# Loading the first V and storing y through two queues, half of the partitions each

**Profiler page.** How to read it: one execution, slowest core, us unless ns; L and a number is a source line. 1 busy time by engine, 2 the same in 40 slices (tenths; PEclk the granted TensorE clock), 3 DMA queues, 4 the chain that set the end, 5 groups by cost and what they waited for, 6 DMA issues and landing times.

```text
span 511.8 us, 7549 instructions
## 1 busy us (share of the span) xinstructions
PE 332.0 (65%) x3133; PEld 312.9 (61%) x3133; DVE 420.8 (82%) x587; ACT 7.9 (2%) x13; POOL 29.7 (6%) x58
## 2 busy tenths in 40 slices
PE   1447766466864658756467764667756568665786
PEld 0347766466764647756466764667755568655786
DVE  8999978788787879878789787879878789787887
ACT  1000000000000000000000000000000000000004
POOL 2000100000000000100000000000000000030000
PEclk9988878799787888878799787888787997878899
DMA  9999999999999999999999999999999999999995
GB/s 234 247 215 212 249 215 248 215 246 216 215 249 217 247 215 216 250 225 247 215 240 225 219 251 215 247 215 215 247 215 249 215 220 242 217 247 217 211 212 113
DMA packets 7974, 115.49 MB, mean 226 GB/s; under 512 B 1024, under 2 KB 1184, under 8 KB 3744
## 3 DMA queue, kind: packets, MB, share of 16 engines
q0 software_dynamic: 7680, 114.38, 99.1%
q1 hardware_dynamic: 288, 1.04, 0.6%
HBM read 217.81 MB, written 0.00 MB: 426 GB/s over the span
## 4 chain that ended last, share of the span: by engine, by line
DMA 56%; PE 20%; issue 15%; another core or an unknown queue 5%; DVE 3%; POOL 1%; POOLq 0%; DVEq 0%
DMA x_all<-x_main 56%; PE acc L451 20%; DVE top_bits L327 1%; POOL x_all L246 1%; POOL v_in L237 1%; DVE xv L380 0%; DVE top_bits L376 0%; DVE top_bits L370 0%; DVE y_sb L388 0%; DVE xv L386 0%; DVE top_of_row L400 0%; DVE row_wide L410 0%; POOLq L244 0%; DVE row_wide L404 0%
## 5 line engine op out<-in xcount | busy, mean ns | idle before, releaser
L451 PE MATMUL acc<-w_bf,x_all 128*128 128x198 bf16 x3072 | 324.9, 277 | 165.8 <-DMA x_all<-x_main 165.8
L451 PEld LDWEIGHTS acc<-w_bf,x_all 128*128 128x128 bf16 x3072 | 307.7, 110 | 183.6 <-issue 125.2
L327 DVE TENSOR_TENSOR top_bits<-top_bits,x_all 128x2048 uint16<-128x2048 uint16 x192 | 235.1, 1225 | 82.0 <-DMA x_all<-x_main 76.3
L303 DVE TENSOR_REDUCE v_sum<-v_sq 128x12 f32<-128x768 f32 (+1 forms) x33 | 30.9, 936 | 0.0
L310 DVE TENSOR_TENSOR w_bf<-v_rest,w_bf 128x768 bf16<-128x768 f32 x32 | 30.7, 959 | 0.0
L301 DVE TENSOR_TENSOR v_rest<-v_in,w_bf 128x768 f32<-128x768 f32 x30 | 28.5, 951 | 0.0
L299 DVE TENSOR_TENSOR v_sq<-v_in 128x768 f32<-128x768 f32 x30 | 28.5, 951 | 0.0
L246 POOL DMA_DIRECT2D x_all<-x_main x31 | 17.4, 561 | 170.0 <-PE acc L451 140.7
L237 POOL DMA_DIRECT2D v_in<-v_groups x15 | 8.0, 532 | 239.1 <-DVE w_bf L318 239.1
L305 DVE CAST w_bf<-v_rest 128x768 bf16<-128x768 f32 x32 | 17.8, 555 | 0.0
L298 DVE CAST w_bf<-v_in 128x768 bf16<-128x768 f32 x30 | 16.6, 554 | 0.0
(11 more groups left out here) (45 smaller groups left out, 32.7 us busy)
## 6 DMA issues: line engine op xcount, KB each, us to landing
x_all<-x_main POOLq DMA_DIRECT2D x31, 3072.0 KB, 49.1
v_in<-v_groups POOLq DMA_DIRECT2D x15, 780.0 KB, 34.0
x_all<-x_main POOLq DMA_DIRECT2D x1, 2048.0 KB, 45.1
x_all<-x_main POOLq DMA_DIRECT2D x1, 1024.0 KB, 49.4
v_first<-v_start SPq DMA_DIRECT2D x1, 1007.5 KB, 4.9
x_tail<-x_lead POOLq DMA_DIRECT2D x1, 512.0 KB, 51.1
x_tail<-x_mid POOLq DMA_DIRECT2D x1, 512.0 KB, 53.1
x_tail<-x_mid POOLq DMA_DIRECT2D x2, 256.0 KB, 54.0
```

The lines of the kernel that those rows point to most:

```text
L303: nc.vector.reduce_sum(v_sum[:, 0:n], sq, AX_X).then_inc(step, 1)
L327: nc.vector.tensor_tensor(top_bits[:, :], top_bits[:, :], x_sub(s % SLOTS, k).bitcast(U16), ALU.max).then_inc(x_checked, 1)
L451: mm = nc.tensor.matmul(block_of(q), x[:, n * P:(n + 1) * P], w, start=False, stop=False, skip_group_check=True)
```

**Old kernel.**

- median of 3 runs: 513.57 us
- the profiled execution's own time: 513.67 us
- its span: 511.8 us
- mean granted clock of TensorE: 0.848
- VectorE busy: 420.8 us (82%)
- TensorE busy: 332.0 us (65%)
- ScalarE busy: 7.9 us (2%)
- DMA moved: 115.49 MB, mean 226 GB/s

**Reference program.**

```python
xf = x.astype(V.dtype)                    # x: (1024, 50000) int32, V: (50000, 64) f32
xv = xf @ V
sum_sq = jnp.sum(xv * xv, axis=-1)
sq_sum = xf @ jnp.sum(V * V, axis=-1)
second_order = 0.5 * (sum_sq - sq_sum)
linear = g_bias + xf @ bias               # bias: (50000, 1), g_bias: a scalar
y = linear + second_order[:, None]        # (1024, 1)
```

**Patch.** The first V and y are each moved by two transfers instead of one: partitions 0 to 63 are issued by SP as before, partitions 64 to 127 by ScalarE. ScalarE's part of V is its first instruction; its part of y comes behind its squares, when both halves of y are there. Both transfers count on the same semaphore, so their waits ask for 32 instead of 16.

```diff
         @block.sync
         def _(sp):
-            sp.dma_start(v_first[:, :], v_start[:, :]).then_inc(v_first_landed, 16)
+            sp.dma_start(v_first[0:P // 2, :], v_start[0:P // 2, :]).then_inc(v_first_landed, 16)
             sp.wait_ge(y_ready, HALVES)
-            sp.dma_start(out[:, :], y_sb[:, :]).then_inc(y_stored, 16)
+            sp.dma_start(out[0:P // 2, :], y_sb[0:P // 2, :]).then_inc(y_stored, 16)
...
-            sp.wait_ge(y_stored, 16)
+            sp.wait_ge(y_stored, 32)
...
         @block.scalar
...
+            act.dma_start(v_first[P // 2:P, :], v_start[P // 2:P, :]).then_inc(v_first_landed, 16)
             act.wait_ge(constants_set, CONSTANTS)
...
             for i, (of, first, n) in enumerate(SQUARED):
                 sum_squares(i, of, first, n)
 
+            act.wait_ge(y_ready, HALVES)
+            act.dma_start(out[P // 2:P, :], y_sb[P // 2:P, :]).then_inc(y_stored, 16)
             act.wait_ge(flag_ready, 1)
...
         @block.vector
...
-            dve.wait_ge(v_first_landed, 16)
+            dve.wait_ge(v_first_landed, 32)
```

More of the change, by code:

```diff
@@ L437, in _ @@
                                             ALU.mult).then_inc(wide_squares_ready, 1)
-                dve.wait_ge(y_stored, 16)
+                dve.wait_ge(y_stored, 32)
                 dve.wait_ge(g_landed, 16)
```

**Estimate beforehand.** The prediction took the kernel to be bound by its DMA transfers, 99.1% of the span in x's queue. It summed 513.57 - 0.1 (start) - 0.05 (store) = 513.4 us, range 512.8 to 514.2.

**Outcome.** New time over old: 1.004, so close to no change.

The kernel became slower: 515.68 us (median of 6 runs, 515.55 to 515.9) against 513.62 us (6 runs), a ratio of 1.004 with a 95% interval of 1.0029 to 1.0051. The profiled span grew by about the same, from 511.8 to 513.9 us.

A forecast was written before the change was run, and what follows sets the result against it.

The forecast's parts named there:

- The bound, and the slack behind V: Whole kernel and start: DMA transfers bind it; V lands about 5.65 us, first cast 10.05 us, some 4.4 us slack.
- A byte of V moved sooner leaves the engine to x sooner: Start, first V's load: two queues fill idle engine time, freeing engines earlier for x; counted as 0.1 us gained.
- The hole at the start: Engines between 1 and 3 us, busy at 0.35 and 0.79: filling it is worth at most 0.86 us.
- The issue, taken to last 0.39 us on either engine: Start, issuing V's halves from SP and ScalarE: 0.39 us on either engine, one reason for counting only 0.1 us.
- The store, counted as a gain of 0.05 us: End, y's 4.0 KB store: nearly all latency, half the partitions take about as long, ScalarE free to issue; 0.05 us gained.
- The rival: Second queue's later issue or completion wait at the end costs up to 1.5 us, giving 515.1 us; slower had chance 0.06.

**Why the prediction was wrong.**

The change made the kernel slower, 515.68 us against 513.62 us, a ratio of 1.0029 to 1.0051. A change within 0.2% was forecast, at 513.4 us and not above 514.2 us, as the sum of a gain of 0.1 us at the start and one of 0.05 us at the end. The traces show a loss of 1.55 us at the start and of 0.55 us at the end.

**The main cause.** A transfer that writes only 64 neighbouring partitions of SBUF moves its rows more slowly. In a stretch where only rows of V started, a row of 8060 bytes took 0.51 us instead of 0.31 us. The first V held the sixteen DMA engines for 4.68 us instead of 2.99 us, and x, whose queue fills about 99% of the engines' span, starts behind it: from 2.5 to 6 us 16 packets of x started in the kernel before, and none in the changed one. TensorE's first chunk began 1.65 us later and the store of y 1.55 us later. With V alone split this way the kernel took 515.34 us. With V over the same two queues, but each writing every second partition, it took 513.85 us and V 2.80 us of the engines; by columns, each queue writing all 128 partitions, 513.74 us and 3.04 us. With the halves of the partitions kept and only the rows in memory interleaved it stayed at 515.26 us. With both halves on SP's queue the rows of the first took 0.54 us too; there x got in ahead of the second half, and the kernel took 514.30 us. So it is which partitions are written at one time, and neither the second queue nor what is read.

The Trainium skill has this mechanism in "SBUF — State Buffer", section "Door 1: The DMA port swizzle (why `[64,N]` ≈ `[32,N]`)": partitions 0 to 63 are reached through 8 of the 16 ports by which transfers write, and 64 to 127 through the others. By that section's table in the Trainium skill, alternate partitions lie behind all the ports. The traces agree: the neighbouring halves are slow (0.51 us a row), and alternate partitions (0.34 us) are not. No run here shows the ports themselves. "DMA: Bandwidth & Descriptors", section "Rules for kernel authors", of the Trainium skill advises against two transfers to disjoint halves of the partitions because they serialize. The trace bears it out: one half landed after 4.8 us, as late as the whole V did in 4.9 us, and the other after 7.2 us. Going one after the other is not the loss by itself, though: the alternate partitions went so too, landed after 3.6 and 4.8 us, and cost nothing that could be measured.

**The bound, and the slack behind V: right.** The kernel is bound by its transfers, and VectorE made its first cast of V at 10.05 us before and after, though V landed 2.3 us later. The lateness of V itself cost nothing.

**"A byte of V moved sooner leaves the engine to x sooner", counted as a gain of 0.1 us: this step failed.** It looked at bytes, which stayed the same, and took for granted that they would hold the engines as long as before. In this kernel, whose engines are busy for nearly the whole span, a transfer costs the time that its packets hold them, and that grew by 1.69 us, so the start lost 1.55 us instead of gaining 0.1 us. The hole at the start, which two queues were to fill, was moved rather than filled: from 1 to 2 us the engines were 0.35 busy before and idle after, from 2 to 3 us 0.79 before and 0.99 after.

**The issue, taken to last 0.39 us on either engine: wrong.** Only SP's issue of all 128 partitions had been read. It took 0.57 us with halves. It took 0.55 us for alternate partitions too, 0.56 us for a half issued by SP alone, and 0.38 and 0.39 us for the two queues with all 128 partitions each. So it goes with the 64 rows and not with two engines that issue at once. It isn't the main cause, since alternate partitions have the longer issue and not the loss.

**The store, counted as a gain of 0.05 us: wrong in sign and size.** That it is nearly all latency was right, but half of it did not take "about as long". The issue took 0.51 us instead of 0.35 us, the halves landed 1.7 and 2.0 us after it began instead of 1.5 us, and the span went on for 2.41 us from there instead of 1.86 us. With the store alone split the kernel took 514.20 us against 513.53 us (1.0004 to 1.0022). Of the 0.55 us the longer issue can account for 0.16 us. In the trace the packets of ScalarE's half start behind those of SP's, from 512.8 us on, when 76 of SP's 80 had started, and the second landing comes 0.3 us after the first, which is most of the rest. Why they do was not tried.

**The rival: near in time, mostly wrong in place.** A fixed cost of the second queue of up to 1.5 us at the end was named, and 515.1 us. The end did pay, but 0.55 us; three quarters of the loss were made at the start.

**What to carry to other kernels.**

Where transfers bound the kernel, count what a change does to the time that the engines are held, even for a load with microseconds of slack before its consumer. No way of cutting V over two queues gained time here. A cut by columns or into alternate partitions cost nothing that could be measured, and a cut into neighbouring halves made the same bytes hold the engines 1.6 times as long (4.68 against 2.99 us). A store of 4 KB at the very end was nearly all latency, 1.5 us to landing, and a second issue added 0.55 us to it.

**What the runs showed that was not expected.**

- The issue of a transfer of 64 rows took longer than that of 128 rows: 0.55 to 0.58 us against 0.38 to 0.39 us for V, and 0.51 to 0.56 us against 0.34 to 0.37 us for y. Why stays open.
- The slow rate depends on what the other DMA engines write at that moment: in the run with both halves on one queue, rows of one half took 0.54 us when all engines wrote that half, and rows of the other 0.33 us when they went out among packets of x.
- With two queues, one half's packets mostly went before the other's, instead of side by side: from 2.5 to 4.2 us the changed kernel's trace has packets of SP's queue alone. The two halves by columns did go side by side. Had the neighbouring halves done so, both halves of SBUF would have been written at once; whether the rows would then have been fast no run shows, and why they don't go so stays open.
